# Slot table by indirect scatter, edge places on GpSimd, and a deeper ring of gathered rows in a graph network kernel

### Which function is being tuned?

```python
def ref(x, W_in, b_in, W_agg, W_self, b_hid, W_out, b_out, edge_index):
    h = x @ W_in + b_in                       # x: 50000 x 256, all weights 256 x 256
    deg = jnp.maximum(segment_sum(ones, dst, n), 1.0)[:, None]
    for l in range(3):
        agg = segment_sum(h[src], dst, n) / deg      # 25000 edges
        h = relu(agg @ W_agg[l] + h @ W_self[l] + b_hid[l])
    return h @ W_out + b_out
x = _layernorm(x + ref(...), axis=-1)
```

### Which lines change?

The slot table is no longer added up in PSUM. VectorE writes for every edge one number (place and source together) and the first slot of its bucket into `edge_data` in the preparation. GpSimd adds the rank, puts edges beyond the last slot out of bounds, and writes the column's 128 numbers to a table in HBM (`slot_tab`, zeroed in the preparation) by an indirect DMA. TensorE keeps `before` and `notbefore`. Four columns run in every two groups instead of three, so that the columns end after 49 of 65 pairs of groups; one-hots are made two columns ahead in four buffers. Then the table is read back, turned by TensorE and taken apart in between groups, and the places go to HBM (`lo_tab`). The first middle pass reads each group's places back spread over all partitions (`lo_rows`), in place of `spread_lo`. Gathered rows in the middle passes have four places instead of two. The split of the weights of layers 1 and 2 moves out of the preparation into the first pass, and the buffers of the path for overfull buckets, which does not run with these edges, share memory.

```diff
# first pass, GpSimd (new)
+            def scatter(i, e):
+                if edge := column(i, e):
+                    k, b, n = edge
+                    if not (isinstance(n, int) and n == 0):
+                        wait(pool, scattered[b], 16 * n)
+                        pool.sem_inc(issue, 1)
+                    nc.gpsimd.tensor_copy(m.edge_now[:, b, :], m.edge_data[:, bass.ds(k, 1), :]).then_inc(copied, 1)
+                    wait(pool, rank_read, k + 1)
+                    pool.sem_inc(issue, 1)
+                    nc.gpsimd.tensor_scalar(m.rank_far[:, b:b + 1], m.rank[:, b:b + 1], float(P), float(FAR),
+                                            ALU.is_ge, ALU.mult).then_inc(far_done, 1)
...
+                    nc.gpsimd.tensor_scalar(m.edge_slot[:, b:b + 1], m.edge_now[:, b, 1:2], m.rank[:, b:b + 1],
+                                            m.rank_far[:, b:b + 1], ALU.add, ALU.add).then_inc(place_done, 1)
...
+                    nc.gpsimd.indirect_dma_start(
+                        out=m.slot_tab[:, :], out_offset=bass.IndirectOffsetOnAxis(ap=m.edge_slot[:, b:b + 1], axis=0),
+                        in_=m.edge_now[:, b, 0:1], in_offset=None,
+                        bounds_check=NBK * P - 1, oob_is_err=False).then_inc(scattered[b], 16)
# first pass, VectorE
-                    for n, number in enumerate((m.num_lo_f, m.num_hi_f)):
-                        last = v.tensor_scalar(m.at_slot[:, b, n, :], m.iota_w[:, 0:P], m.rank[:, b:b + 1],
-                                               number[:, bass.ds(k, 1)], ALU.is_equal, ALU.mult)
-                    last.then_inc(at_slot_done, 1)
...
+                read_ranks(i, 2 * r)
+                onehots(i, 2 * r + 2)
+                split_lo(i, r)
+                read_ranks(i, 2 * r + 1)
+                evacuate_t(i, r)
+                onehots(i, 2 * r + 3)
# first pass, TensorE
-                    count(RANK, m.notbefore[:, :], b)
-                    for n in range(2):
-                        last = count(SLOT, m.at_slot[:, b, n, :], b)
-                    last.then_inc(counted, 1)
+                    wait(pe, rank_read, k + 1)
+                    count(RANK, m.notbefore[:, :], b).then_inc(counted, 1)
...
+                ranks(i, 2 * r)
+                transposes(i, r)
+                messages(i, r)
+                totals(i, 2 * r)
+                ranks(i, 2 * r + 1)
+                selves(i, r)
+                totals(i, 2 * r + 1)
# first pass, SyncE, between the groups behind the last column
+                if turn == 0:
+                    for e in range(4):
+                        sp.wait_ge(scattered[e], 16 * (EK // 4))
+                    for t in range(m.RT):
...
+                        sp.dma_start(m.tab_rows[0:n, t, :], ...).then_inc(table_in, 16)
# middle pass
-        a = Gathering(nc, m, layer, 2, sem)
+        a = Gathering(nc, m, layer, 4, sem)
...
+            def load_lo(g, q):
+                sp.dma_start(m.lo_rows[:, q, :], m.lo_tab[bass.ds(g * HALVES * P, HALVES * P), :].rearrange(
+                    "n o -> o n").partition_broadcast(P)).then_inc(lo_in[q], 16)
...
-                    if not (isinstance(place.g, int) and place.g < 2):
-                        wait(pool, gath_lo_done, place.g - 1)
+                    if not (isinstance(place.g, int) and place.g < 4):
+                        wait(pool, gath_lo_done, place.g - 3)
...
-            def spread_lo(i, r):
-                if place := at(i, r, 3):
-                    g, q = place.g, place.q
-                    wait(pe, a.index_done, a.columns * (g + 1))
-                    wait(pe, degree_done, g)
-                    for h in range(HALVES):
-                        last = nc.tensor.transpose(m.ps[:, DEG, h * P:(h + 1) * P],
-                                                   m.lo[:, q, h:h + 1].to_broadcast([P, P]), m.ident[:, :])
-                    last.then_inc(lo_spread, 1)
```

More of the change, by code:

```diff
@@ L61, in at, with run @@
         return Place(g, (u // 2) * i + o // 2, o % 2, (i + o // 4) if u == 4 else None, o % 4)
-    def run(self, engine, step, lead=0, flush=0, loop=True):
+    def run(self, engine, step, lead=0, flush=0):
         u = self.unroll
[L65 to L69, removed]
         end = (self.groups - 5) // u
-        for i in range(2):
-            for r in range(u):
-                step(i, r)
+        self.run_before(engine, step, lead, 2)
         with engine.Fori(2, end) as i:
@@ L76, in run, with run_before, run_after, run_in_two @@
                 step(i, r)
-        for g in range(u * end, self.groups + flush):
-            step(g // u, g % u)
+        self.run_after(engine, step, end, flush)
+    def run_before(self, engine, step, lead, end):
+        for g in range(-lead, self.unroll * end):
+            step(g // self.unroll, g % self.unroll)
+    def run_after(self, engine, step, start, flush=0):
+        for g in range(self.unroll * start, self.groups + flush):
+            step(g // self.unroll, g % self.unroll)
+    def run_in_two(self, engine, step, change, between, late_step, lead=0):
+        u = self.unroll
+        end = (self.groups - 5) // u
+        self.run_before(engine, step, lead, 2)
+        with engine.Fori(2, change) as i:
+            for r in range(u):
+                step(i, r)
+        for i in range(change, change + 4):
+            for r in range(u):
+                step(i, r)
+            between(i - change)
+        with engine.Fori(change + 4, end) as i:
+            for r in range(u):
+                late_step(i, r)
+        self.run_after(engine, late_step, end)
 def rows_of(table, g):
@@ L264, in _ @@
[L264 to L284, removed]
@@ L285, in _ @@
-            link(v.tensor_tensor(m.num_hi_f[:, :], m.num_hi_f[:, :], a[:, :], ALU.add))
+            link(v.tensor_scalar(a[:, :], a[:, :], 683.0, None, ALU.mult))
+            link(v.tensor_scalar(a[:, :], a[:, :], 11, None, ALU.logical_shift_right))
+            link(v.scalar_tensor_tensor(rest[:, :], a[:, :], float(-GROUP), m.tgt_f[:, :], ALU.mult, ALU.add))
+            v.tensor_scalar(m.lo_f[:, :], rest[:, :], float(HALF), None, ALU.mult)
+            link(v.tensor_scalar(b[:, :], rest[:, :], 171.0, None, ALU.mult))
@@ new lines, in _ @@
+            link(v.tensor_scalar(b[:, :], b[:, :], 9, None, ALU.logical_shift_right))
+            v.tensor_scalar(half[:, :], b[:, :], float(HALF), None, ALU.is_ge)
+            link(v.scalar_tensor_tensor(m.lo_f[:, :], b[:, :], 1.0 - TPG * HALF, m.lo_f[:, :], ALU.mult, ALU.add))
+            v.scalar_tensor_tensor(m.bucket_f[:, :], a[:, :], float(HALVES), half[:, :], ALU.mult, ALU.add)
+            link(v.scalar_tensor_tensor(m.lo_f[:, :], half[:, :], float(-HALF), m.lo_f[:, :], ALU.mult, ALU.add))
@@ L287, in _ @@
+            v.tensor_scalar(m.edge_data[:, :, 1], m.bucket_f[:, :], float(P), None, ALU.mult)
+            link(v.tensor_scalar(rest[:, :], m.lo_f[:, :], 1.0, 65536.0, ALU.add, ALU.mult))
+            v.tensor_tensor(m.edge_data[:, :, 0], rest[:, :], m.src_i[:, :], ALU.add)
             dve.wait_ge(act_s, 1)
@@ L380, in self_product, with finish_tables @@
     return last
-def finish_tables(nc, m, dve, dve_s, RANK, SLOT):
+def finish_tables(nc, m, dve, link, part, RANK, SLOT):
     NBK = m.NBK
     v = nc.vector
[L386 to L404, removed]
+    if part == 0:
+        link(v.tensor_scalar(m.tab_a[:, :], m.ps[:, RANK, 0:NBK], float(P), None, ALU.is_gt))
+        link(v.reduce_max(m.flag_f[:, :], m.tab_a[:, :], mybir.AxisListType.X))
+        v.tensor_copy(m.flag_i[:, :], m.flag_f[:, :])
+        link(v.tensor_copy(m.row_i[:, :, :], m.tab_rows[:, :, :]))
+        link(v.tensor_scalar(m.row_i[:, :, :], m.row_i[:, :, :], 16, None, ALU.logical_shift_right))
+    elif part == 1:
+        link(v.tensor_scalar(m.tab_rows[:, :, :], m.row_i[:, :, :], 1.0, None, ALU.subtract))
+        link(v.tensor_copy(m.slot_i[:, :], m.ps[:, SLOT, 0:NBK]))
+        link(v.tensor_scalar(m.slot_src[:, :], m.slot_i[:, :], 16, None, ALU.logical_shift_right))
+        link(v.tensor_scalar(m.slot_lo[:, :], m.slot_src[:, :], 1.0, None, ALU.subtract))
+    else:
+        link(v.tensor_scalar(m.slot_i[:, :], m.slot_i[:, :], 65535, None, ALU.bitwise_and))
+        v.tensor_scalar(m.tab_b[:, :], m.slot_lo[:, :], 0.0, float(FAR), ALU.is_lt, ALU.mult)
+        link(v.tensor_copy(m.tab_a[:, :], m.slot_i[:, :]))
+        link(v.tensor_tensor(m.slot_src[:, :], m.tab_a[:, :], m.tab_b[:, :], ALU.add))
 def first_pass_and_buckets(nc, m):
@@ L422, in first_pass_and_buckets @@
         onehot_done, ranked = sem("onehot_done"), sem("ranked")
-        rank_read, at_slot_done, counted = sem("rank_read"), sem("at_slot_done"), sem("counted")
-        tables = sem("tables")
+        rank_read, place_done, counted = sem("rank_read"), sem("place_done"), sem("counted")
+        far_done = sem("far_done")
+        scattered = [sem(f"scattered{e}") for e in range(4)]
+        copied, issue, tables = sem("copied"), sem("issue"), sem("tables")
```

(171 more changed lines are left out.)

92 lines of the change are left out of this document (43 added, 49 removed).

### What did one profiled run look like?

The page is one execution under the profiler, slowest core; times in us unless marked ns, Lnnn a source line. Parts: engine busy times, 40 slices in busy tenths (PEclk is TensorE's granted clock), DMA queues, the critical chain, the costliest instruction groups (busy, mean ns, idle before and its releaser), DMA issues. The chain is left out here.

```text
span 2792.7 us, 67838 instructions
## 1 busy us (share of the span) xinstructions
PE 2717.7 (97%) x18622; PEld 2637.6 (94%) x18622; DVE 1897.9 (68%) x5434; ACT 1652.4 (59%) x3411; POOL 1140.1 (41%) x1985
## 2 busy tenths in 40 slices
PE   7999999999989999999998999999999899999997
PEld 6999999999989999999998999999999889888886
DVE  6666666666667777777775666666666477777775
ACT  2333333333346666666665666666666588888887
POOL 0000000000034444444444555555656477676764
PEclk9999999999989999999999999999999999999998
DMA  4555555555557777777775878778787699999997
GB/s 158 203 203 205 205 204 204 205 204 204 203 186 258 259 261 257 256 257 259 260 258 201 266 270 270 263 269 269 268 271 263 207 315 319 321 312 314 315 316 246
DMA packets 267144, 696.96 MB, mean 250 GB/s; under 512 B 44855, under 2 KB 47351, under 8 KB 267111
## 3 DMA queue, kind: packets, MB, share of 16 engines
q1 hardware_dynamic: 229383, 619.61, 62.7%
q0 software_dynamic: 37728, 76.95, 11.3%
HBM read 362.26 MB, written 360.27 MB: 259 GB/s over the span
## 5 line engine op out<-in xcount | busy, mean ns | idle before, releaser
L650 POOL DMA_INDIRECT gath<-t_tab,idx x786 | 834.3, 1061 | 474.2 <-POOL inv L646 229.6
L345 PE MATMUL ps<-w_hi,hT_hi 128*128 128x256 f32 x2358 | 690.4, 293 | 0.0
L681 DVE TENSOR_TENSOR v_buf<-ps,in_buf 128x768 f32<-128x768 f32 x393 | 376.2, 957 | 453.9 <-PE ps L842 323.5
L345 PE MATMUL ps<-w_hi,hT_lo 128*128 128x256 f32 x2358 | 665.3, 282 | 0.0
L345 PE MATMUL ps<-w_lo,hT_hi 128*128 128x256 f32 x2358 | 663.5, 281 | 0.0
L643 POOL COPY idx<-slot_src 128x2 int32 (+1 forms) x393 | 119.7, 305 | 1139.2 <-POOLq L413 783.0
L377 PE MATMUL ps<-hT_hi,w_hi 128*128 128x384 f32 x1572 | 529.8, 337 | 0.0
L377 PE MATMUL ps<-hT_lo,w_hi 128*128 128x384 f32 x1572 | 529.4, 337 | 0.0
L377 PE MATMUL ps<-hT_hi,w_lo 128*128 128x384 f32 x1572 | 529.2, 337 | 0.0
L765 ACT ACTIVATE p_out<-ps,bias_c 128x384 f32<-128x384 f32 x524 | 275.9, 577 | 304.7 <-PE ps L377 304.7
L345 PEld LDWEIGHTS ps<-w_lo,hT_hi 128*128 128x128 f32 x2358 | 448.4, 190 | 0.0
(11 more groups left out here) (146 smaller groups left out, 4671.4 us busy)
## 6 DMA issues: line engine op xcount, KB each, us to landing
t_tab<-t_out SPq DMA_DIRECT2D x393, 384.0 KB, 2.4
p_tab<-p_out SPq DMA_DIRECT2D x393, 384.0 KB, 2.6
in_buf<-p_tab SPq DMA_DIRECT2D x393, 384.0 KB, 4.4
in_buf<-in_x SPq DMA_DIRECT2D x130, 384.0 KB, 3.2
x_buf<-in_x SPq DMA_DIRECT2D x130, 384.0 KB, 5.4
out<-p_out SPq DMA_DIRECT2D x130, 384.0 KB, 6.3
gath<-t_tab,idx POOLq DMA_INDIRECT x786, 3.6
w_f<-in_L_gnn_W_self SPq DMA_DIRECT2D x3, 256.0 KB, 3.4
```

The lines of the kernel that those rows point to most:

```text
L345: last = nc.tensor.matmul(out, h[:, q, c, j * P:(j + 1) * P], w[layer][:, c, D:WIDE], start=n == 0, stop=n == 3 * C - 1)
L650: nc.gpsimd.indirect_dma_start(out=m.gath[:, HALVES * s + h, :], out_offset=None, in_=m.t_tab[self.layer - 1][:, :], in_offset=bass.Indire ...
L681: self.nc.vector.tensor_tensor(m.v_buf[:, q, :].rearrange("p (c n) -> p c n", c=C), m.ps[:, bank:bank + C, 0:GROUP], m.in_buf[:, q, :].rea ...
```

### What were the times without the change?

| | |
|---|---|
| time, median of 3 runs | 2795.0 us |
| time of the profiled execution | 2794.97 us |
| its span in the trace | 2792.7 us |
| mean granted TensorE clock | 0.988 |
| TensorE matmul busy | 2717.7 us, 97%, 18622 instructions |
| VectorE busy | 1897.9 us, 68% |
| ScalarE busy | 1652.4 us, 59% |
| GpSimd busy | 1140.1 us, 41% |
| moved by DMA | 696.96 MB, 250 GB/s on average |

### What was expected?

The prediction took TensorE to bound the stages that the change touches. Its terms, 47 + 24 + 4 + 4 - 4 = 75 us, led to a forecast of 2720 us, with a range of 2690 to 2755 us.

### What happened to the run time?

Change in run time: -0.46%.

With the change the kernel takes 2782.1 us, the median of 7 runs (2777.8 to 2788.1), beside 2796.2 us before, the median of 7 (2793.9 to 2798.2): a ratio of 0.9954, with a 95% interval of 0.9944 to 0.9963. It is faster by half a per cent, some 14 us where 75 us were forecast. The profiled execution after the change has a span of 2784.2 us, 8.5 us under the one before.

The account below looks back on a forecast made before the run.

Parts of the forecast that it names:

- The bound: First and middle passes: TensorE, busy 719 of 730 us over most of the first, bounds them; what leaves its stream shortens the span.
- The suspect: First pass: GpSimd's column work, some 2.0 us against 2.7 us between columns, becomes the new suspect; chance of slower 0.06.
- A column of 4.2 us: First pass: GpSimd's chain of waits could stretch 196 columns to 823 us, making the kernel about 2830 us.
- The slot matmuls: First pass: each of 196 columns loses two slot matmuls of 0.12 us each; 392 of them save 47 us.
- The transposes of places: First middle pass: without the two transposes a group comes down to the second's rate, 0.18 us times 131, or 24 us.
- Four places bring nothing: Middle passes: four places for gathered rows bring nothing inside a pass where TensorE never waits.
- The end of the first pass: TensorE's 4.25 us standstill there is mostly the chain taking the table apart, now done between groups: about 4 us saved.
- The preparation: Before the first pass: the shorter chain on VectorE gives perhaps 4 us more.
- The turn inside the first pass: Middle of the first pass: SyncE and VectorE wait for the last scatter, a cost of 4 us.
- VectorE's share of 66% to 76%: In the stages that the change touches, VectorE is busy 66% to 76%, while TensorE is the bound.

### Why was the prediction right or wrong?

**The bound.** The prediction held that TensorE bounds the first pass and will go on doing so, so that what leaves its stream shortens the span. This is the step that failed. The main cause of the small gain is that placing and scattering the edges on GpSimd takes 3.16 us a column of 128 edges, while TensorE and VectorE can keep 2.69 us. GpSimd copies a column's numbers, tests each rank against the bucket's end, adds up the place and sends the transfer, and for 1.16 us of a column it stands idle ahead of a step that needs the result of the one before. So the first pass became 27 us longer instead of 47 us shorter. With exactly the same work on GpSimd, only put so that the transfer of one column goes out between the test and the place of the next, the kernel took 2681.8 us instead of 2782.1: 100 us that the order of the chain had cost. One more dependent instruction in the chain, 0.40 us a column, made it 2857.2 us.

**The suspect.** GpSimd's new chain was named as the strongest way to a slower kernel, and then cleared: 1.06 us for a transfer and three operations of about 0.3 us made 2.0 us against 2.7 us between columns. The busy time was right (1.90 us measured), but busy time is not the time that a chain takes. The idle time ahead of an instruction that needs the result before it, 0.30 and 0.86 us, was missing from the sum. It could have been read beforehand: in the middle passes of the kernel before, 0.87 us lie between GpSimd's last copy and the gather that uses it.

```profile
1004.17 0.18 POOL L644 COPY lo<-slot_lo 128x2 f32 x1
1005.22 1.28 POOL L650 DMA_INDIRECT gath<-t_tab,idx  x1 [0.87 <-POOL lo L644]
```

The GPSIMD Engine Reference of the Trainium skill says in its section on instruction dispatch that completion holds up whatever waits on the instruction's semaphore, and not the next GpSimd instruction. The traces agree: the test, which needs nothing from the copy ahead of it, starts 0.09 us after the copy's end, while the place, which waits for the test, starts 0.30 us after the test's end.

The price of this danger was wrong as well. A column of 4.2 us was put down as 196 columns in 823 us, and this as the first pass. But the columns fill only 98 of its 131 groups, and 33 groups of 4.85 us, 160 us, follow. With these the first pass is as long as before, 752 us, at 3.0 us a column already, and 3.16 us make 779 us, which is what was measured (778.9).

**The slot matmuls, 47 us.** The forecast was that each of the 196 columns gives back its two slot matmuls, 0.12 us each. The mechanism was right: with the transfers sent one column later the first pass was 751.7 - 678.9 = 73 us shorter than before. A group with columns takes 5.35 us in that run and one without 4.84 us, so two columns of two matmuls cost 0.51 us, 0.13 us each, and 392 of them 50 us. A group before took 5.79 us, 0.95 us over one without columns, where six such matmuls make 0.77 us. So about 0.18 us a group, 23 us over the pass, were something else. Most of it is a wait in the trace before. Once in every two groups the count of a column stands right behind the slot matmuls of the one ahead of it, and the one-hot that it reads comes too late; PEld is the loading of weights ahead of a matmul:

```profile
439.86 0.41 PE L577 MATMUL ps<-oh_bucket,at_slot 128*128 128x262 f32 x2
440.27 0.19 PEld L577 LDWEIGHTS ps<-oh_bucket,before 128*128 128x128 f32 x1 [0.22 <-DVE oh_bucket L510]
440.28 0.39 PE L577 MATMUL ps<-oh_bucket,before 128*128 128x262 f32 x1
440.50 0.85 PE L557 MATMUL ps<-ident,in_buf 128*128 128x128 f32 x6
```

From the two slot matmuls to the count it is 0.42 us where two matmuls take 0.24, and from the count to the transposes 0.22 us instead of 0.12: 0.28 us in two groups. The overlapping matmul records hide it, and the weight loads show it. The change makes the one-hots two columns ahead, and the run with the later transfers has no such wait; a run with the one-hots alone put back was not made. The rest is the product by W_agg (18 matmuls), which took 2.24 us a group before and 2.19 us in that run; the cause was not found.

**The transposes of places, 24 us.** Right. The first middle pass lost 30.7 us, and the second, from which nothing was taken, 6.4 us; the difference is 24 us. From start to start the two transposes held TensorE for 0.14 us a group, and the product by W_agg right behind them took 2.23 us against 2.17 us in the second pass, 0.20 us together, or 26 us. No run put the transposes back alone.

**Four places bring nothing.** For the second middle pass this was right: with gathers two ahead instead of four it took 661.8 us, the same as with four. Its 6.4 us lie mostly in the product by W_agg, 2.17 us a group before and 2.13 us after; why is not known. For the first it was wrong, because the change itself came with slower gathers, 6.4 us to land instead of 3.4: with gathers two ahead this pass took 704.4 us, which is 43 us more than with four and 12 us more than before the change. Without the deeper ring the gain of the first middle pass would have been a loss.

**The end of the first pass, 4 us.** The forecast was that TensorE's 4.25 us of standing still at the end of the pass are mostly the chain that takes the table apart. Wrong: the turn took 22.5 us, as before (22.4). Before, VectorE's chain on the table ended at 788.0 us of the span, while the last p_tab store had only been issued at 787.1 us and GpSimd began at 789.9. TensorE's last matmul of the pass started at 785.6 us, so GpSimd began 4.2 us behind it; after the change, without the chain, it is 4.2 us again (806.7 to 810.9). This is the timeline after:

```profile
808.12 0.33 SPq L460 DMA_DIRECT2D p_tab<-p_out  x1
...
810.92 0.18 POOL L721 COPY idx<-slot_src 128x2 int32<-128x2 int32 x1 [162.93 <-POOLq L418]
...
818.43 0.53 PE L936 MATMUL ps<-pick,gath_hi 128*128 128x192 f32 x1 [11.41 <-DVE gath_lo L891]
```

GpSimd begins 2.8 us after the last store is issued, in both kernels, and TensorE then waits for the first gathered rows (the last line). So by the two traces the store and the barrier behind it set the turn, and the chain ran beside them. Reading "idle, released by GpSimd" as time of the chain was the mistake.

**The preparation, 4 us,** for a shorter chain on VectorE ahead of the first pass, was right in kind: the first evacuation came 6.2 us earlier. **The turn inside the first pass, 4 us,** for the wait until the last edges have landed in the table, was too small: TensorE waited 7.9 us for the table, and with GpSimd no longer behind, the part of the pass after the last column took 12 us less. VectorE's share of 66% to 76% is 62% to 76% by the rows that it was read from; nothing hung on it.

### What carries over to other kernels?

Work that moves to an idle engine is to be priced by its chain from one round to the next, with the waits for its own results, not by the busy time of its instructions; such waits can be read from a place where the engine already uses what it has just written. If the chain is too long, put the next round's independent steps between a result and its use before taking work away. Where a transfer is added to a pass, read the landing times of those that were there again, and with them the depth of their ring: here the gathers took 3 us longer, and a ring that had been ample was not.

### What did the runs show of the hardware?

- GpSimd's copy, test and place on one or two numbers a partition took 0.18 to 0.39 us (one place right behind a transfer 0.54), and one that needed the result before it started 0.19 to 0.31 us after that had ended. In the kernel after it was 0.86 us from the end of the operation that writes the indices to the start of the indirect transfer; the copy and the test of another column went into it, but 0.41 to 0.57 us stayed idle ahead of the transfer. The transfer itself held GpSimd for 1.08 us.
- Reads of 128 KB that spread one row over all 128 partitions landed in 4.9 us in the median, while the gathers of the same pass went from 3.4 to 6.4 us and the traffic from 258 to 296 GB/s.
- A TensorE shown as busy can have time to give. Between 100 and 200 us of the first pass its matmuls were busy for 99.9 us before the change and its weight loads for 97.9 us, and 0.14 us a group were waits; with the later transfers both were busy for all 100 us. In the second middle pass both shares were full before and after, and yet the pace between evacuations went from 5.14 to 5.09 us, with the product by W_agg at 2.17 and 2.13 us.
